# The last residual sum of two batches moved to TensorE, and one bf16 piece of the softmax shift computed instead of copied

## Chip, cores and metric

The kernel runs on one core of one Trainium2 chip. The metric is the device time of one execution in microseconds (us). Five engines work side by side: TensorE (PE in the rows; PEld is its weight load), VectorE (DVE), ScalarE (ACT), GpSimd (POOL) and SyncE (SP, which only starts DMAs here). They order themselves by semaphores.

## What is computed

One decoder layer over x of shape (4, 512, 256): a gated recurrence with an MLP, a causal cross attention with 16 heads of 16 features, and a mixture of 48 experts in which each expert picks its 64 best tokens. The parts that matter here are the softmax and the very end:

```python
scores = jnp.where(causal, jnp.einsum('bhqd,bhkd->bhqk', Q, K) * scale, -jnp.inf)
attn = jax.nn.softmax(scores, axis=-1)
...
vals, idx = jax.lax.top_k((xf @ Wr.T).T, cap)          # 48 experts, cap = 64 tokens each
y = expert(xf[idx]) * softmax(vals)[..., None]
out = jnp.zeros_like(xf).at[idx.reshape(-1)].add(y.reshape(-1, D))
x = _layernorm(x + out, axis=-1)                       # no scale, no shift
```

## The kernel before

The 2048 tokens lie in SBUF as 4 batches of 4 tiles of 128 tokens, each tile 128 x 256 in fp32. `X` and `Y` hold 16 such tiles each. The order of work on each engine is written out by hand; nothing is scheduled by a program.

**Attention.** It goes over batches, groups of 4 heads, and 4 slots within a group (`pe_slot`, `dve_slot`, `act_slot`, `pool_slot`). While TensorE, ScalarE and GpSimd work on the exponentials of one group, VectorE already takes the row maxima (line 1111) of the next one's scores. The softmax is shifted by the maximum of each row, and this shift enters the score matmul as extra rows of its operand in bf16. So that nothing is lost, `negate` (from line 1116) splits -m into three bf16 pieces `nst[..., 0..2]`: the first is bf16(-m) (line 1121), the rest `Mr` = -m - piece 0 in fp32 (line 1123), the second piece is `Mr` copied to bf16 (line 1126, a CAST), and the third is `Mr` - piece 1 (line 1128). The semaphore `mneg` counts them, and VectorE waits for its own previous instruction before each. TensorE turns the three pieces by 4 transposes (`minus_max`, line 1795), ScalarE copies them into the operand `QTs` (line 1473), and only then may the next group's shifted scores (line 1811) run. There are 16 groups, so `negate` runs 16 times. Beside it GpSimd masks the probabilities of each slot (line 796, 64 times, some 0.63 us each).

**The end.** The results of 22 of the 24 expert pairs are added to rows in DRAM, in four separate copies (`sums`): copies 2 and 3 take the odd pairs of the first 18 (the "odd sums"), copies 0 and 1 the others and the residual. The last two pairs are added by TensorE instead, by matmuls against 0/1 matrices (`kept_part`, line 2030, into PSUM at `final_sum`). For every batch the four copies come back by DMA: copies 2 and 3 into `apart_sums[0]` and `apart_sums[1]`, joined by VectorE (line 1313, semaphore `joined`); copy 1 into `Y` (line 666, semaphores `home1_in`) and copy 0 into `X` (line 667, `fin_in`), in the order Y, X of batch 0, then 1, 2, 3. Then GpSimd adds `apart_sums[0]` to `Y` (line 878, semaphore `three`), VectorE adds `Y` to `X` (`four`, line 1345, semaphore `fsum`), and for batches 1 to 3 TensorE adds `X` to the kept parts in PSUM, by a matmul of an identity (`join_part`, line 2035, two matmuls of 128x512 in fp32 for a batch, each of which is two rows of the trace; semaphore `fjoin`). Batch 0's kept part is added by VectorE (line 1360).

**The last norm.** For each batch VectorE takes mean and variance (`spread`: 4 BN_STATS, line 1351, and 4 BN_AGGR, line 1354), GpSimd makes the scale and shift from them in four small steps (lines 884 to 893), ScalarE applies them to 4 tiles (line 1583), and SP stores the batch (line 670). For batch 3 VectorE makes two of GpSimd's steps (lines 1371 and 1372), GpSimd the power and the shift (lines 897 and 900), VectorE normalises two tiles (line 1376) and ScalarE the other two (line 1588), which the ScalarE queue itself stores (line 1591) as the last transfer.

Of the kernel before, what the change touches and what calls it, by code (L numbers as in the profile page):

```python
# [10 lines left out]
ALU = mybir.AluOpType  # L11
# [4 lines left out]
B, T, D = 4, 512, 256  # L16
# [115 lines left out]
def build(nc, x, ctx_in, w_in, w_gate, w_out, coupling, w_mlp1, w_mlp2, w_q, w_kv, w_o, w_r,  # L132
# [7 lines left out]
    with stack:  # L140
        def sb(name, shape, dt=F32):
            return stack.enter_context(nc.sbuf_tensor(name, shape, dt))

        def sem(name):
            return stack.enter_context(nc.semaphore(name))

        def signal(name, per, unit=1):
            return Signal(sem(name), per, unit)
# [4 lines left out]
        def bank(n, k=1):  # L153
            return PS[:, n * 512:(n + k) * 512]

        X = sb("X", [P, B * TT, D])
# [20 lines left out]
        Mr = sb("Mr", [P, TT, GH])  # L177
# [7 lines left out]
        def carve(n):  # L185
# [38 lines left out]
              for n in range(2)]  # L224
# [31 lines left out]
                 for w in slot]  # L256

        apart_sums = [slot[n][:, 0:B * TT * D].rearrange("p (a d) -> p a d", d=D)
                      for n in (RING - 1, 0)]
# [109 lines left out]
        mneg = signal("mneg", NG * 4)  # L369
# [34 lines left out]
        joined = sem("joined")  # L404
# [12 lines left out]
        home1_in = [sem(f"home1_in{n}") for n in range(B)]  # L417
        fin_in = [sem(f"fin_in{n}") for n in range(B)]
        fsum = sem("fsum")
        three = sem("three")  # L420
# [257 lines left out]
        def _(pool):  # L678
# [162 lines left out]
            def rows_of(p, u):  # L841

                pool.tensor_copy(sidx[u % RING], jcol[:, bass.ds(p, 1)]).then_inc(six.s, 1)
# [24 lines left out]
            for p in range(NP - KEPT):  # L868
# [2 lines left out]
                    gather(p + RING, p % RING, again=True)  # L871
                if p + 1 < NP - KEPT:
                    rows_of(p + 1, p + 1)
            for b in range(B):
                tiles = slice(b * TT, (b + 1) * TT)
                pool.wait_ge(joined, b + 1)
                pool.wait_ge(home1_in[b], 16)
                pool.tensor_tensor(Y[:, tiles, :], Y[:, tiles, :], apart_sums[0][:, tiles, :],
                                   ALU.add).then_inc(three, 1)
            pool.wait_ge(three, B)  # L880
            for b in range(B - 1):
                tiles = slice(b * TT, (b + 1) * TT)
                pool.wait_ge(fvar, (b + 1) * TT)
# [20 lines left out]
        def _(dve):  # L904
# [211 lines left out]
            def negate(b, g):  # L1116

                m, d = Mx[:, g % 2], nst[:, g % 2]
                dve.wait_ge(mxs.s, mxs.now(b, NSH * (g + 1)))
                dve.wait_ge(ntp.s, ntp.now(b, g - 1) if g >= 2 else ntp.before(b, NG + g - 1))  # L1120
                dve.tensor_scalar(d[:, :, :, 0], m, -1.0, None, ALU.mult).then_inc(mneg.s, 1)
                dve.wait_ge(mneg.s, mneg.now(b, 4 * g + 1))
                dve.scalar_tensor_tensor(Mr[:], m, -1.0, d[:, :, :, 0], ALU.mult, ALU.subtract)\
                    .then_inc(mneg.s, 1)
                dve.wait_ge(mneg.s, mneg.now(b, 4 * g + 2))
                dve.tensor_copy(d[:, :, :, 1], Mr[:]).then_inc(mneg.s, 1)
                dve.wait_ge(mneg.s, mneg.now(b, 4 * g + 3))
                dve.tensor_tensor(d[:, :, :, 2], Mr[:], d[:, :, :, 1], ALU.subtract)\
                    .then_inc(mneg.s, 1)
# [63 lines left out]
            for share in SCORED:  # L1193
                for banks in share:
                    maxima((0, 0), banks)
            negate(0, 0)
            ln_out_norm(B - 1)
            slots(0, dve_slot, first=True)
# [141 lines left out]
            def four(b):  # L1340

                tiles = slice(b * TT, (b + 1) * TT)
                dve.wait_ge(fin_in[b], 16)
                dve.wait_ge(three, b + 1)
                dve.tensor_tensor(X[:, tiles, :], X[:, tiles, :], Y[:, tiles, :], ALU.add)\
                    .then_inc(fsum, 1)

            def spread(b, tile_of):

                for t in range(TT):  # L1350
                    dve.bn_stats(fstats[:, b * TT + t, :], tile_of(t)).then_inc(fstat, 1)
                for t in range(TT):
                    dve.wait_ge(fstat, b * TT + t + 1)
                    dve.bn_aggr(fmv[:, b * TT + t, :], fstats[:, b * TT + t, :]).then_inc(fvar, 1)
# [4 lines left out]
            x0 = X[:, 0:TT, :].rearrange("p t d -> p (t d)")  # L1359
            dve.tensor_tensor(x0, x0, bank(0, 2), ALU.add).then_inc(fsum, 1)  # L1360
            four(1)
            dve.wait_ge(fsum, 2)
            spread(0, lambda t: X[:, t, :])
            four(2)
            four(3)
            for b in range(1, B):
                dve.wait_ge(fjoin, b + 1)
                spread(b, lambda t: final_sum(b, t))
# [226 lines left out]
        def _(pe):  # L1595
# [79 lines left out]
            for v in range(2):  # L1675
                mm = pe.matmul(PS[:, v * D:(v + 1) * D], cb_s, wout_s[:, v, :],
                               start=True, stop=True)
# [355 lines left out]
            def join_part(b, n, part):  # L2033
                rows_of = slice(b * TT + 2 * n, b * TT + 2 * n + 2)
                return pe.matmul(bank(SUMS_IN[b][n]), ident[:],
                                 part[:, rows_of, :].rearrange("p t d -> p (t d)"),
                                 start=False, stop=True, skip_group_check=True)

            pe.wait_ge(offs, 3 + NPC)
            tokens(0, 0, 0)  # L2040
# [32 lines left out]
            for tile in range(B * TT):  # L2073
                mm = kept_part(NP - KEPT + 1, tile)
                if tile == TT - 1:
                    mm.then_inc(fjoin, 1)
            for b in range(1, B):
                pe.wait_ge(fsum, b + 2)
                for n in range(2):
                    mm = join_part(b, n, X)  # L2080
                mm.then_inc(fjoin, 1)
# [52 lines left out]
```

## Time and profile before

| | |
|---|---|
| median of 3 runs | 675.73 us (675.65 to 678.65) |
| profiled execution, its own time | 675.93 us |
| its span, first to last instruction | 674.2 us |
| TensorE busy | 590.0 us (88%) |
| VectorE busy | 374.1 us (55%) |
| ScalarE busy | 275.0 us (41%) |
| GpSimd busy | 197.5 us (29%) |

The rows below come from the profiled execution. Its own time lies 1.73 us over its span and 0.20 us over the median. Times in the rows count from the span's start. A row of the timeline gives start, length, engine, line and operation, output and input with their shapes, and in brackets how long the engine stood idle before it and what ended that. A row that merges several instructions (x4) spans from the start of the first to the end of the last.

### The profile page before, as it was taken

The numbers are of one execution on the slowest core, as the hardware profiler recorded it, in microseconds if no ns is written. First come the engines' busy times: TensorE is split into PE (matmuls) and PEld (weight loads), VectorE is DVE, ScalarE is ACT, GpSimd is POOL, SyncE is SP. The second block draws the span as 40 slices with busy tenths as digits, with TensorE's granted clock in tenths as the row PEclk, the third lists the DMA queues.
The fourth block names the chain that finished last, engine by engine and source line by source line (L and its number), as shares of the span: only waits on it lengthen the run. The fifth ranks groups of instructions, "written<-read, shape, count | busy, mean of one in ns | idle before, by whom it ended". The sixth has DMA issues, their size and how long they took to land.

```text
span 674.2 us, 11091 instructions
## 1 busy us (share of the span) xinstructions
PE 590.0 (88%) x3890; PEld 340.5 (51%) x3890; DVE 374.1 (55%) x786; ACT 275.0 (41%) x455; POOL 197.5 (29%) x237
## 2 busy tenths in 40 slices
PE   6999999999988889999998988770399999999993
PEld 3648567584744445554555544330145545554571
DVE  5853624143357757696778668149823333434645
ACT  3160341504207766566677656610043233333304
POOL 2343303133223111221312122210134444342355
PEclk9999999999989989999999989995699999999996
DMA  8794000010650173056214660129269999999873
GB/s 277 266 381 163 0 0 0 1 38 29 197 130 17 63 204 79 1 168 187 55 48 126 184 269 19 45 84 402 96 229 382 396 392 392 405 395 389 267 258 124
DMA packets 43713, 120.66 MB, mean 179 GB/s; under 512 B 6213, under 2 KB 28437, under 8 KB 40597
## 3 DMA queue, kind: packets, MB, share of 16 engines
q1 hardware_dynamic: 38372, 113.33, 46.5%
q0 software_dynamic: 4320, 6.03, 4.1%
q10 hardware_dynamic: 976, 0.73, 0.4%
q8 instruction: 25, 0.41, 0.2%
q14 instruction: 20, 0.16, 0.1%
HBM read 96.14 MB, written 21.83 MB: 175 GB/s over the span
## 4 chain that ended last, share of the span: by engine, by line
PE 74%; DVE 12%; ACT 7%; issue 4%; DMA 2%; POOL 1%; SPq 0%; POOLq 0%; DVEq 0%; ACTq 0%
PE PS L1988 12%; PE PS L1656 8%; PE PS L1665 8%; PE PS L1824 5%; PE PS L1744 4%; PE PS L1811 4%; PE PS L1785 4%; PE PS L2020 4%; PE PS L2001 3%; ACT arena L1473 2%; DVE Mx L1111 2%; PE PS L1763 2%; PE PS L1627 2%; PE PS L1644 2%; PE PS L1781 2%
## 5 line engine op out<-in xcount | busy, mean ns | idle before, releaser
L1111 DVE TENSOR_REDUCE Mx<-PS 128x1 f32<-128x384 f32 (+3 forms) x176 | 103.8, 634 | 40.6 <-PE PS L1785 39.4
L1485 ACT ACTIVATE arena<-PS 128x512 f32<-128x512 f32 (+1 forms) x176 | 90.6, 560 | 48.4 <-PE PS L1811 47.2
L796 POOL TENSOR_SCALAR_AFFINE_SELECT arena<-arena 128x512 f32<-128x512 f32 x64 | 40.6, 635 | 166.6 <-ACT arena L1485 166.6
L1811 PE MATMUL PS<-arena 108*128 108x512 bf16 (+3 forms) x256 | 62.9, 308 | 12.2 <-ACT arena L1473 5.6
L1785 PE MATMUL PS<-arena 96*128 96x128 bf16 (+3 forms) x256 | 63.8, 307 | 0.0
L1656 PE MATMUL PS<-arena 128*128 128x512 f32 x128 | 56.1, 593 | 3.2 <-ACT arena L1395 1.6
L1665 PE MATMUL PS<-arena 128*128 128x256 f32 x256 | 55.9, 379 | 0.0
L1602 PE MATMUL PS<-ident,identb 128*128 128x512 bf16 x82 | 23.8, 436 | 33.2 <-DVE Y L1236 29.4
L1665 PEld LDWEIGHTS PS<-arena 128*128 128x128 f32 x256 | 48.6, 190 | 6.6
L1557 ACT ACTIVATE X<-X 128x512 f32<-128x512 f32 x48 | 29.4, 630 | 53.1 <-DVE X L1285 53.1
L1278 DVE COPY X<-PS 128x512 f32<-128x512 f32 x24 | 16.6, 690 | 61.6 <-PE PS L1988 52.3
L1824 PE MATMUL PS<-arena 128*32 128x128 f32 (+3 forms) x512 | 47.6, 444 | 1.0 <-POOL arena L796 1.0
L1781 PE MATMUL PS<-causal,identb 128*128 128x128 bf16 (+2 forms) x176 | 44.5, 253 | 3.8 <-DVE X L1024 1.7
L1473 ACT ACTIVATE arena<-PS 12x1024 bf16<-12x1024 bf16 x32 | 30.8, 1008 | 40.5 <-PE PS L1795 40.4
L1988 PE MATMUL PS<-ring_a,X 128*64 128x512 f32 x192 | 43.8, 598 | 0.5 <-ACT X L1546 0.5
L1988 PE MATMUL PS<-arena,X 128*64 128x512 f32 x192 | 43.8, 598 | 0.0
L1811 PEld LDWEIGHTS PS<-arena 108*128 108x128 bf16 x256 | 21.8, 98 | 40.4 <-ACT arena L1485 14.0
L1656 PEld LDWEIGHTS PS<-arena 128*128 128x128 f32 x128 | 24.2, 190 | 32.5 <-issue 31.9
L1395 ACT ACTIVATE arena<-PS,vec 128x512 f32<-128x512 f32 x16 | 11.4, 774 | 67.9 <-PE PS L1611 67.9
L1285 DVE TENSOR_TENSOR X<-PS,Y 128x512 f32<-128x512 f32 x48 | 31.0, 685 | 10.4 <-PE PS L2001 9.3
L854 POOL DMA_INDIRECT sums<-row x14 | 22.3, 1593 | 47.8 <-DVE row L1296 47.8
L712 POOL TENSOR_SCALAR ve<-mv 128x4 f32<-128x4 f32 x16 | 3.7, 229 | 106.2 <-DVE mv L923 97.4
(209 smaller groups left out, 986.7 us busy)
## 6 DMA issues: line engine op xcount, KB each, us to landing
ring_a<-experts SPq DMA_DIRECT2D x12, 2048.0 KB
arena<-experts SPq DMA_DIRECT2D x12, 2048.0 KB, 16.8
arena<-pieces SPq DMA_DIRECT2D x192, 64.0 KB, 2.3
ring_a<-experts SPq DMA_DIRECT2D x12, 512.0 KB, 8.9
sums<-zrow SPq DMA_DIRECT2D x3, 2048.0 KB, 21.1
arena<-experts SPq DMA_DIRECT2D x12, 512.0 KB, 18.9
pieces<-arena SPq DMA_DIRECT2D x4, 768.0 KB, 3.8
pieces<-ring_a SPq DMA_DIRECT2D x4, 768.0 KB, 3.7
```

The lines of the kernel that those rows point to most:

```text
L796: pool.affine_select(out=pb[j % 2][:, :, 0:P], in_=pb[j % 2][:, :, 0:P], compare_op=ALU.is_ge, fill=0.0, base=0, pattern=[[0, GH], [1, P]] ...
L1111: dve.tensor_reduce(Mx[:, g % 2, i, heads[0]:heads[-1] + 1], bank(score_banks[(g * NSH + u) % 3])[:, 0:len(heads) * w] .rearrange("p (h n) ...
L1285: dve.tensor_tensor(hb[:, a * 512:(a + 1) * 512].rearrange("p (c n) -> p c n", c=8), bank(3 + a).rearrange("p (c n) -> p c n", c=8), b1_s[ ...
L1473: act.activation(QTs[SK:SX, GH * g + 2 * m:GH * g + 2 * m + 2, :], wide(spare(0).bitcast(BF16)[SK:SX, 0:T], 2), ACT.Copy)\
L1485: act.activation(pb[j % 2][:, heads[0]:heads[-1] + 1, 0:w], bank(exp_banks[(g * NSH + n) % 2])[:, 0:len(heads) * w] .rearrange("p (h n) -> ...
L1656: mm = pe.matmul(bank(HIDDEN[m % 4]), wm1_s[:, k, m * P:(m + 1) * P], xT2[:, k, :], start=(k == 0), stop=(k == KT - 1))
L1665: mm = pe.matmul(PS[:, 6 * 512 + t * D:6 * 512 + (t + 1) * D], hid[:, m, t * P:(t + 1) * P], wm2_s[:, m, :], start=(m == 0), stop=(m == MT ...
L1781: pe.matmul(o[:, 0:len(heads) * w].rearrange("p (h n) -> p h n", h=len(heads)) [:, :, i * P:w], identb[:], wide(causal[:], len(heads)), st ...
L1785: mm = pe.matmul(o[:, a * w:(a + 1) * w], QTs[0:SK, g * GH + h, i * P:(i + 1) * P], KTs[0:SK, g * GH + h, 0:w], start=False, stop=True, sk ...
L1811: mm = pe.matmul(bank(exp_banks[(g * NSH + n) % 2])[:, a * w:(a + 1) * w], KTs[0:SX, g * GH + h, j * P:(j + 1) * P], QTs[0:SX, g * GH + h, ...
L1824: mm = pe.matmul(bank(6)[VW * h:VW * (h + 1), j * P:T], Vb[:, j, g * GH + h, :], pb[j % 2][:, h, 0:T - j * P], start=(j == 0), stop=(j == ...
L1988: mm = pe.matmul(bank(1 + n)[CAP * e:CAP * (e + 1), :], xgT[:, k, CAP * e:CAP * (e + 1)], w1_of[u][:, e, k, n * 512:(n + 1) * 512], start= ...
```

## The change

It has two parts. In `negate` the second piece is no longer the copy of `Mr` but is computed again from the maxima and the first piece, rounded to bf16 on the way out; the wait ahead of it goes. At the end, GpSimd adds the odd sums to `Y` for batches 0 and 1 alone. For batches 2 and 3 VectorE adds `Y` to `X` as soon as both have landed, and TensorE adds the odd sums to PSUM by four more identity matmuls, which stand ahead of all its other joins. VectorE also does `four(2)` and `four(3)` before the statistics of batch 0 rather than after them.

```diff
@@ GpSimd, the end
-            for b in range(B):
+            for b in range(2):
                 tiles = slice(b * TT, (b + 1) * TT)
                 pool.wait_ge(joined, b + 1)
                 pool.wait_ge(home1_in[b], 16)
                 pool.tensor_tensor(Y[:, tiles, :], Y[:, tiles, :], apart_sums[0][:, tiles, :],
                                    ALU.add).then_inc(three, 1)
-            pool.wait_ge(three, B)
+            pool.wait_ge(three, 2)
@@ VectorE, negate
-                dve.wait_ge(mneg.s, mneg.now(b, 4 * g + 2))
-                dve.tensor_copy(d[:, :, :, 1], Mr[:]).then_inc(mneg.s, 1)
+                dve.scalar_tensor_tensor(d[:, :, :, 1], m, -1.0, d[:, :, :, 0], ALU.mult,
+                                         ALU.subtract).then_inc(mneg.s, 1)
@@ VectorE, four
-                dve.wait_ge(three, b + 1)
+                if b < 2:
+                    dve.wait_ge(three, b + 1)
+                else:
+                    dve.wait_ge(home1_in[b], 16)
@@ VectorE, the end
             four(1)
+            four(2)
+            four(3)
             dve.wait_ge(fsum, 2)
             spread(0, lambda t: X[:, t, :])
-            four(2)
-            four(3)
@@ TensorE, join_part and the end
-                                 start=False, stop=True, skip_group_check=True)
+                                 start=False, stop=(part is X), skip_group_check=True)
...
+            pe.wait_ge(joined, B)
+            for b in range(2, B):
+                for n in range(2):
+                    join_part(b, n, apart_sums[0])
             for b in range(1, B):
                 pe.wait_ge(fsum, b + 2)
```

On VectorE, at the end of the program, stood these rows after the last odd-sum join (`X<-X,Y` is `four`, `row` holds the statistics):

```order
532 L1345 TENSOR_TENSOR X<-X,Y 128x1024 [waits three,fin_in0]
533 L1360 TENSOR_TENSOR X<-X,PS 128x1024 [waits fsum,fjoin]
534 L1345 TENSOR_TENSOR X<-X,Y 128x1024 [waits three,fin_in1]
535 L1351 BN_STATS row<-X 128x6 [waits fsum]
536 L1351 BN_STATS row<-X 128x6 x3
537 L1354 BN_AGGR row<-row 128x2 [waits fstat] x4
538 L1345 TENSOR_TENSOR X<-X,Y 128x1024 [waits three,fin_in2]
539 L1345 TENSOR_TENSOR X<-X,Y 128x1024 [waits three,fin_in3]
540 L1351 BN_STATS row<-PS 128x6 [waits fjoin]
```

And these stand there now (lines are 3 higher):

```order
532 L1348 TENSOR_TENSOR X<-X,Y 128x1024 [waits three,fin_in0]
533 L1363 TENSOR_TENSOR X<-X,PS 128x1024 [waits fsum,fjoin]
534 L1348 TENSOR_TENSOR X<-X,Y 128x1024 [waits three,fin_in1]
535 L1348 TENSOR_TENSOR X<-X,Y 128x1024 [waits home1_in2,fin_in2]
536 L1348 TENSOR_TENSOR X<-X,Y 128x1024 [waits home1_in3,fin_in3]
537 L1354 BN_STATS row<-X 128x6 [waits fsum]
538 L1354 BN_STATS row<-X 128x6 x3
539 L1357 BN_AGGR row<-row 128x2 [waits fstat] x4
540 L1354 BN_STATS row<-PS 128x6 [waits fjoin]
```

Two additions moved ahead of batch 0's statistics, and they wait for the last two DMAs instead of GpSimd.

On TensorE the last rows before were the kept parts and six joins:

```order
1236 L2030 MATMUL PS<-row,ring_a 128x256 x15
1237 L2035 MATMUL PS<-X,ident 128x512 [waits fsum]
1238 L2035 MATMUL PS<-X,ident 128x512
1239 L2035 MATMUL PS<-X,ident 128x512 [waits fsum]
1240 L2035 MATMUL PS<-X,ident 128x512
```

Now the four matmuls of the odd sums (`arena`) stand between them:

```order
1236 L2033 MATMUL PS<-row,ring_a 128x256 x15
1237 L2038 MATMUL PS<-arena,ident 128x512 [waits joined]
1238 L2038 MATMUL PS<-arena,ident 128x512 x3
1239 L2038 MATMUL PS<-X,ident 128x512 [waits fsum]
1240 L2038 MATMUL PS<-X,ident 128x512
```

The joins of `X` are the same six as before, each four matmuls later in the queue.

## Rows read from the trace of the kernel before

**Rows 1.** Chain that ended last, end of the program: start us, length us, what.

```profile
644.67 8.96 DMA Y<-sums
...
656.44 3.29 DVE X L1345
...
659.77 6.55 PE PS L2035 x8
...
666.34 1.42 DVE row L1351 x4
```

**Rows 2.** Windows: length, busy PE, PEld, DVE, ACT, POOL, clock granted, DMA share, GB/s.

```profile
654.20:656.20 2.00, 1.97 (x5) 0.66 (x4) 1.53 (x8) 0.00 (x0) 2.00 (x1) 1.00 0.60 246
656.20:659.77 3.57, 0.00 (x0) 0.00 (x0) 3.33 (x2) 0.00 (x0) 3.48 (x3) 0.85 0.01 6
659.77:663.00 3.23, 3.23 (x4) 1.52 (x5) 2.70 (x9) 0.58 (x2) 2.73 (x6) 0.50 0.00 0
```

**Rows 3.** Timeline, TensorE, kept parts and the first joins.

```profile
642.04 12.35 PE L2030 MATMUL PS<-row,ring_a 128*128 128x256 f32 x56
...
654.23 1.94 PE L2035 MATMUL PS<-X,ident 128*128 128x512 f32 x4
```

**Rows 4.** Timeline of the other engines in the last 28 us.

```profile
646.44 0.44 SPq L667 DMA_DIRECT2D X<-sums  x1
...
652.91 1.23 DVE L1345 TENSOR_TENSOR X<-X,Y 128x1024 f32<-128x1024 f32 x1 [1.00 <-POOL Y L878]
...
654.05 1.40 DVE L1351 BATCH_NORM_STATS2 row<-X 128x6 f32<-128x256 f32 x4
...
655.36 0.36 DVE L1354 BATCH_NORM_AGGREGATE row<-row 128x2 f32<-128x6 f32 x4
...
662.11 0.35 DVE L1354 BATCH_NORM_AGGREGATE row<-row 128x2 f32<-128x6 f32 x4
662.42 2.08 ACT L1583 ACTIVATE X<-X,row 128x256 f32<-128x256 f32 x4 [22.00 <-POOL row L893]
...
662.55 0.23 POOL L884 TENSOR_SCALAR row<-row 128x4 f32<-128x4 f32 x1 [0.16 <-DVE row L1354]
...
664.26 0.24 POOL L893 TENSOR_SCALAR row<-row 128x4 f32<-128x4 f32 x1
...
664.54 1.93 ACT L1583 ACTIVATE X<-PS,row 128x256 f32<-128x256 f32 x4
...
670.80 0.41 ACTq L1591 DMA_DIRECT2D out<-X  x1
```

**Rows 5.** DMA issues of `X`, batches 2 and 3: KB, us from issue to landing.

```profile
X<-sums SPq DMA_DIRECT2D x1, 512.0 KB, 9.5
...
X<-sums SPq DMA_DIRECT2D x1, 512.0 KB, 11.0
```

**Rows 6.** Timeline, the negation of one group, and two rows of another.

```profile
215.22 0.64 POOL L796 TENSOR_SCALAR_AFFINE_SELECT arena<-arena 128x512 f32<-128x512 f32 x1
215.34 0.54 DVE L1123 SCALAR_TENSOR_TENSOR Mr<-Mx,nst 128x16 f32<-128x16 f32 x1
...
232.14 0.17 DVE L1123 SCALAR_TENSOR_TENSOR Mr<-Mx,nst 128x16 f32<-128x16 f32 x1
232.24 0.63 POOL L796 TENSOR_SCALAR_AFFINE_SELECT arena<-arena 128x512 f32<-128x512 f32 x1 [1.32 <-ACT arena L1485]
232.35 0.57 DVE L1126 CAST nst<-Mr 128x16 bf16<-128x16 f32 x1
232.95 0.19 DVE L1128 TENSOR_TENSOR nst<-Mr,nst 128x16 bf16<-128x16 f32 x1
...
233.19 0.22 PE L1795 MATMUL PS<-identb,nst 128*12 128x128 bf16 x1 [1.80 <-DVE nst L1128]
```

**Rows 7.** The instructions of line 1126: ns min/median/max, first and last start.

```profile
L1126 DVE CAST nst<-Mr x16: 181/566/568, 200.9 to 422.8; 128x16 bf16<-128x16 f32 x16
```

**Rows 8.** Waits: TensorE's for the third piece, us in total, times, longest.

```profile
PE PS L1795 <- DVE nst L1128: 9.3, 6, 3.0
```

## Prediction

> **What bounds the kernel now.** I read the chain of waits first. TensorE carries most of it, and both parts of the change touch short stretches in which TensorE stands still: the very end, and sixteen places in the attention. So each is costed in its own stretch.
>
> The end first [rows 1]. The reader should see a relay. The DMA of `Y` for batch 2 lands at 653.63. GpSimd adds the odd sums, VectorE's addition follows (3.29 us), then TensorE's joins of batches 2 and 3 (6.55 us), the statistics of batch 3 from 666.34, and the last scale and store. Three things in it are slow. The addition takes 3.29 us where the same one for batch 1 takes 1.23 [rows 4], because GpSimd is adding at that time. TensorE is idle from 656.2 to 659.77, and afterwards its clock is 0.50, that is 1.2 GHz, where it was 1.00 before the pause [rows 2]. And so its eight rows take 6.55 us, some 0.86 us apart; four of the same kind took 1.94 us at the full clock [rows 3], some 0.45 apart.
>
> Then the attention. TensorE waits six times for the third piece of the negated maxima, 9.3 us in all [rows 8]; in the other ten groups it still has other work when the piece comes, or filler matmuls, or waits for something else. In five of the six the group looks like the one at 232 [rows 6]: the CAST takes 0.57 us instead of 0.18, the common case over all groups [rows 7]. It starts 0.11 us after GpSimd's mask (line 796, 0.63 us) and ends 0.05 us after it. The sixth, at 395, is the longest wait of the six; its CAST is a short one, as in the group at 215, where the earlier instructions are held instead.
>
> **The end, step by step.** TensorE's queue gets four matmuls, eight rows. The odd sums are joined long before, so no row waits. The kept parts end at 654.2 [rows 3] and twenty rows follow without a gap: 8 for the odd sums, 4 for batch 1, 4 for batch 2, 4 for batch 3. At 0.45 us each and about 0.15 for the last to drain, batch 1 is joined at 659.8, batch 2 at 661.6, batch 3 at 663.4. Before, batch 3 was joined at 666.3. I take 0.45 because TensorE is busy without pause from 642 on, at clock 1.00 [rows 2]; the other bound is 0.86, priced as a rival below.
>
> VectorE: `four(2)` and `four(3)` no longer meet GpSimd, so 1.22 us each instead of 3.29 and 1.21. But the second needs `X` of batch 3. That DMA is issued at 646.44 and lands 11.0 us later, at 657.4 [rows 4, 5]; that of batch 2, 9.5 us after its issue, comes at 654.9. Before, nobody waited for either. So `four(2)` runs at 655 to 656.2 and `four(3)` from 657.5 to 658.7. Only then comes batch 0's statistics, which stood at 654.05 before. They take 1.67 us (654.05 to 655.72) [rows 4]; the next instruction starts some 0.08 us before the last one ends. So they end at about 660.3, and I call this time e. The other three batches need 1.62 us each: 661.9, 663.5, 665.2. TensorE's joins are ready just in time for each. Batch 3's statistics thus start at 663.6 instead of 666.34, 2.7 us earlier.
>
> GpSimd and ScalarE do not give all of this through. GpSimd is free of its last two additions, but batch 0's statistics now end at 660.3 instead of 655.7. From batch 1 before: statistics end at 662.46, GpSimd's four steps run from 662.55 to 664.50, ScalarE starts at 664.54 [rows 4]; 2.08 us in all. So ScalarE starts on batch 0 at e + 2.08 = 662.4, which is just where it started before. It then needs 2.08 us for batch 0, 1.95 for batch 1 and 1.95 for batch 2 (1.93 and a gap), with GpSimd's 1.95 for each keeping pace, and comes to batch 3 at 668.4. Its two tiles take 1.02 us, and the last store is issued at 669.45. Before it was issued at 670.80 [rows 4]. What follows it stays as it is. **The end gains 1.35 us**; ScalarE is the one that is late next.
>
> **The negation, step by step.** The new instruction reads two operands in SBUF, as line 1123 does. It waits for nothing but its turn. An instruction that follows without a wait starts about 0.09 us before the one ahead ends (652.91 + 1.23 against 654.05) [rows 4]. So it starts 0.09 us after line 1123's start, not 0.21 after it as the CAST does, and that is 0.01 us before GpSimd's mask starts. Two outcomes are possible, and here lies the choice.
>
> If it is through before the mask takes hold, it ends at 0.27 after line 1123's start. The last piece, two operands in SBUF as well, then meets the mask in its place, and ends when the mask does, at 0.77 or so (mask end 0.73, plus the 0.02 to 0.05 us by which both blocked instructions of rows 6 outlast it). Before, it ended at 1.00. That is 0.22 us in each of five groups. If the mask comes first, the new instruction is held like line 1123 at 215.34, which took 0.54 us and not 0.17 [rows 6]. It then ends where the CAST ended, and the gain is nothing. I take the first: the mask at 232.24 began while line 1123 was still running, and took 0.63 us, as long as one without a VectorE instruction beside it, so an instruction on GpSimd seems to take hold some time after its recorded start. The margin is a hundredth of a microsecond, so this is a weak choice. In the sixth group the saved wait and the overlap give some 0.12 us. **The negation gains 5 x 0.22 + 0.12 = 1.2 us**, bounds 0.1 and 1.2. It reaches the end since TensorE, ScalarE and again TensorE (lines 1795, 1473, 1811) follow each other directly there. The other ten groups gain nothing: TensorE's own work covers them. No DMA or queue lies behind it.
>
> The Trainium skill (SBUF — State Buffer, § Who interferes with whom) says that a VectorE instruction with two SBUF inputs contends with a GpSimd instruction that reads SBUF, as a cast in a two-port mode does, and that whichever is issued first holds the shared ports for the whole instruction. The row at 215.34 agrees on the first point; the mask reads SBUF. So the page speaks against the idea that computing in place of copying escapes GpSimd: it moves only the order. By the page the case is decided by who starts first, which would give 1.2 us if the new instruction does and 0.1 if not.
>
> **Sum.** Against the profiled execution's own 675.93 us: 675.93 - 1.35 - 1.2 = 673.4. That execution lies 0.2 us over the median, within what the runs differ by. A measurement of this kernel can tell about 0.5%, 3.4 us, from no change: under 672.35 is faster, over 679.1 slower.
>
> **The rivals.**
> *A: the computed piece is held too* (the change doesn't do what it says). For it: 0.01 us of margin, and line 1123 at 215.34. Against it: the mask's late hold. Only 0.1 us is left of the negation: 674.5.
> *B: the end gains more.* `X` of batch 3 may land earlier; the DMA engines were nearly empty in its last 1.2 us (share 0.01) [rows 2], so a few late packets decide. With e 1.4 us earlier, TensorE's join of batch 1 at 659.8 becomes the limit, and ScalarE reaches batch 3 at 667.5 and not 668.4: another 1.0 us, 672.4.
> *C: it lands later.* Everything from e on shifts with it. 1.4 us later, at 658.8, the end gains nothing: 674.7. To be slower than before on the whole it would have to be 2.6 us late. Nothing in the profile asks for that, but this transfer was hidden before and isn't now.
> *D: slower.* TensorE's clock is at the low level during the joins. Twenty rows of 0.86 us from 654.2 put batch 3's join at 671.45. From the start of its statistics to the end of the span it is 7.86 us (666.34 to 674.2), then 1.73 to the execution's time: 681.0, less 1.2 for the negation, 679.8. It decides from 0.60 us a row on, where the join comes at 666.3 as before. Against it: the clock fell only after a pause of 3.6 us, and here there is none, since `X` of each batch is ready before TensorE comes to it (654.1, 656.2, 658.7 against 657.8, 659.7, 661.5).
>
> **How the numbers follow.** The forecast, 673.4 us, 0.50; A 0.24 (674.5); B 0.12 (672.4, half of it under the 0.5% line); C 0.09 (674.7, seldom more than 676); D 0.05 (679.8). The range 672.2 to 675.3 takes in A, most of B and C, and the bounds of the negation; it leaves out D and the tails of B and C. Faster: half of B and a tail of the forecast, 0.12. Slower: D, 0.05. The same: 0.83.
>
> **What would show it.** Right: four rows of about 0.45 us apart for each batch on TensorE without a gap and clock 1.00 up to 663; `four(3)` starting at its DMA's landing near 657.4 and taking 1.2 us; ScalarE busy without a gap from 662.4 to 669.4, less the negation's gain before it; the new instruction 0.17 us long and the last piece about 0.5 us long in groups like that at 232, with TensorE's wait 0.2 us shorter. Wrong: the new instruction at 0.6 us (A); gaps on ScalarE between batches; a clock of 0.50 in the joins (D); a landing of `X` far from 657.4 (B, C).

## The result and the profile after

The changed kernel takes 673.88 us (median of 20 runs, 671.58 to 677.98) where the kernel before takes 676.34 (20 runs, 674.98 to 681.22). The ratio is 0.9968, with a 95% interval of 0.9953 to 0.9983: 2.2 us faster, between 1.1 and 3.2. The profiled execution took 673.53 us with a span of 671.8, 2.4 us less than the one of before. It is no change by the 0.5% bound, as forecast (673.4), but the sum comes out for partly other reasons.

The chain of the changed kernel at the end (start us, length us, what) answers to [rows 1]:

```profile
644.75 11.07 DMA X<-sums
...
655.84 1.22 DVE X L1348
...
657.07 1.32 DVE row L1354 x4
...
659.16 1.06 POOL row L887
...
660.90 0.24 POOL row L884
...
662.94 0.24 POOL row L884
...
664.65 0.25 POOL row L893
...
664.93 1.94 ACT X L1586 x4
666.87 0.91 ACT X L1591 x2
```

The relay is another one. No TensorE row is left in it. It begins with the last load of `X`, which nobody waited for before, and goes over batch 0's statistics and GpSimd's small steps for batches 0, 1 and 2 (they begin at 658.83, 660.90 and 662.94) to ScalarE. The timeline shows TensorE and ScalarE beside it ([rows 3, 4]):

```profile
652.74 3.60 PE L2038 MATMUL PS<-arena,ident 128*128 128x512 f32 x8
...
655.84 1.22 DVE L1348 TENSOR_TENSOR X<-X,Y 128x1024 f32<-128x1024 f32 x1 [1.26 <-DMA X<-sums]
656.18 5.31 PE L2038 MATMUL PS<-X,ident 128*128 128x512 f32 x12
...
660.86 2.07 ACT L1586 ACTIVATE X<-X,row 128x256 f32<-128x256 f32 x4 [21.93 <-POOL row L893]
...
662.89 3.97 ACT L1586 ACTIVATE X<-PS,row 128x256 f32<-128x256 f32 x8
...
667.81 0.41 ACTq L1594 DMA_DIRECT2D out<-X  x1
```

And the windows (columns as in [rows 2]) show the clock at 1.00 through all twenty rows:

```profile
652.60:656.00 3.40, 3.40 (x10) 1.64 (x9) 1.38 (x2) 0.00 (x0) 0.00 (x0) 1.00 0.36 147
656.00:661.50 5.50, 5.49 (x13) 2.09 (x11) 5.50 (x22) 0.64 (x2) 2.25 (x6) 1.00 0.00 0
```

The reader should see twenty rows in 8.8 us without a gap, the addition of batch 3 back at 1.22 us, and ScalarE without a gap of over 0.1 us from 660.86 on. Its last activation ends at 667.77, 0.04 us before the last store is issued.

For the negation, the same group as in [rows 6], timeline of the changed kernel, and below it TensorE's waits for the third piece (us in total, times, longest), as [rows 8]:

```profile
232.36 0.18 DVE L1123 SCALAR_TENSOR_TENSOR Mr<-Mx,nst 128x16 f32<-128x16 f32 x1
232.46 0.18 DVE L1125 SCALAR_TENSOR_TENSOR nst<-Mx,nst 128x16 bf16<-128x16 f32 x1
232.47 0.66 POOL L796 TENSOR_SCALAR_AFFINE_SELECT arena<-arena 128x512 f32<-128x512 f32 x1 [1.31 <-ACT arena L1488]
232.67 0.49 DVE L1128 TENSOR_TENSOR nst<-Mr,nst 128x16 bf16<-128x16 f32 x1
...
233.22 0.22 PE L1798 MATMUL PS<-identb,nst 128*12 128x128 bf16 x1 [1.61 <-DVE nst L1128]
```

```profile
PE PS L1798 <- DVE nst L1128: 8.2, 6, 2.8
```

The computed piece starts 0.01 us before the mask and takes 0.18 us; the third piece is held instead, 0.49 us. The mask takes 0.66 us where it took 0.63. The third piece ends 0.80 us after line 1123's start, where it was 1.00. The waits fall by 1.1 us.

**How the end is measured below.** Between executions the end moves as a whole, because the loads of `Y` and `X` wait for the last scatter to land and for VectorE's last product (line 1296), whichever is later: the first load of `Y` is issued 0.6 to 2.6 us after the first kept-part row. Counted from that first load, to the last store's issue it is 27.9 us before (642.88 to 670.80) and 26.6 after (641.18 to 667.81); from the issue to the span's end 3.4 and 4.0; together 31.3 and 30.6. **The end gains 0.7 us**, not 1.35. The sum of the two parts repeats to within 0.2 us in every trace with the same end. The parts by themselves do not: the kernel before with fillers (below) has 27.4 and 4.0.

The reason is that the span's end does not hang on the last store's issue but on that of the store of batch 2 (line 670), two stores ahead of it. Here it is in the kernel before, in the changed one, and in the kernel before with fillers:

```profile
669.33 0.38 SPq L670 DMA_DIRECT2D out<-X  x1
```

```profile
666.89 0.38 SPq L670 DMA_DIRECT2D out<-X  x1
```

```profile
672.00 0.38 SPq L670 DMA_DIRECT2D out<-X  x1
```

The spans end at 674.2, 671.8 and 676.9, so it is 4.9 us from there to the end each time, and 4.8 to 5.0 us in all thirteen traces of this document that store everything, although the last store is issued 1.47, 0.92 and 0.92 us after this one, and up to 1.83 us after it in the others. For much of that time the DMA engines are full; a window of the changed kernel (columns as in [rows 2]):

```profile
669.00:670.50 1.50, 0.00 (x0) 0.00 (x0) 0.00 (x0) 0.00 (x0) 0.00 (x0) 0.50 1.01 349
```

Counted from the first load, batch 2's store moved from 26.45 to 25.71 us. These are the 0.7 us.

### The profile page after: what moved, and what is told of

Read it like the earlier page. It is cut to its first block, busy times and chain, and to the rows that moved or that the text cites. A ratio compares the mean times of both kernels' runs of the same rounds, so it can differ in the third digit from the quotient of the medians.

```text
span 671.8 us, 11103 instructions
## 1 busy us (share of the span) xinstructions
PE 590.8 (88%) x3898; PEld 341.6 (51%) x3898; DVE 370.2 (55%) x786; ACT 275.0 (41%) x455; POOL 190.7 (28%) x235
## 4 chain that ended last, share of the span: by engine, by line
PE 74%; DVE 11%; ACT 7%; issue 3%; DMA 3%; POOL 1%; SPq 0%; DVEq 0%; ACTq 0%; POOLq 0%
PE PS L1991 13%; PE PS L1659 8%; PE PS L1668 8%; PE PS L1827 4%; PE PS L1747 4%; PE PS L1814 4%; PE PS L1788 4%; PE PS L2023 4%; PE PS L2004 4%; ACT arena L1476 2%; PE PS L1766 2%; PE PS L1630 2%; DVE Mx L1111 2%; PE PS L1647 2%; PE PS L1784 2%
## 5 line engine op out<-in xcount | busy, mean ns | idle before, releaser
L1285 DVE TENSOR_TENSOR X<-PS,Y 128x512 f32<-128x512 f32 x48 | 31.0, 686 | 10.5 <-PE PS L2004 9.3
## 6 DMA issues: line engine op xcount, KB each, us to landing
arena<-experts SPq DMA_DIRECT2D x12, 2048.0 KB, 17.2
arena<-experts SPq DMA_DIRECT2D x12, 512.0 KB, 16.4
```

The lines of the kernel that those rows point to most:

```text
L1285: dve.tensor_tensor(hb[:, a * 512:(a + 1) * 512].rearrange("p (c n) -> p c n", c=8), bank(3 + a).rearrange("p (c n) -> p c n", c=8), b1_s[ ...
```

## The experiments

Times are medians. Each ratio is to runs of the kernel before on the same chip, whose medians were 676.07 us (beside negation only, end only, wait kept and batch 0 first), 676.70 (beside changed again, TensorE pause, less stored and interleaved), 676.24 (beside the first three filled runs) and 676.95 (beside the last). The ratios are estimated from the runs of both kernels and differ from the quotient of the medians by up to 0.2%. "Load to issue" runs from the first load of `Y` to the last store's issue, "to end" from there to the span's end. "Interval (3,1)" is the time from the transposes of group 1 of batch 3 to those of the group after it, of which more below. "Waits" are TensorE's for the third piece.

| run | us | ratio [95%] | load to issue, to end | waits | interval (3,1) |
|---|---|---|---|---|---|
| before | 676.34 | 1 | 27.92, 3.40 | 9.3 | 14.84 |
| changed | 673.88 | 0.9968 [0.9953, 0.9983] | 26.63, 3.99 | 8.2 | 16.51 |
| changed again | 675.65 | 0.9965 [0.9937, 0.9994] | 26.58, 3.97 | 9.2 | 16.41 |
| negation only | 675.25 | 0.9970 [0.9942, 0.9997] | 28.01, 3.34 | 9.2 | 16.44 |
| end only | 676.36 | 1.0007 [0.9984, 1.0030] | 26.70, 4.01 | 10.5 | 14.87 |
| computed, wait kept | 675.67 (one) | | 26.80, 3.95 | 10.5 | 14.90 |
| TensorE pause | 679.35 (one) | | 32.41, 3.97 | 9.2 | 15.07 |
| less stored | 673.44 (one) | | 26.53, 2.87 | 9.2 | 16.50 |
| batch 0 first | 672.82 | 0.9943 [0.9920, 0.9966] | 25.62, 4.04 | 9.3 | 16.50 |
| interleaved | 672.33 | 0.9925 [0.9899, 0.9951] | 24.76, 3.06 | 9.2 | 16.55 |
| changed, filled | 674.20 | 0.9969 [0.9946, 0.9992] | 26.57, 3.97 | 5.0 | 14.55 |
| before, filled | 677.52 | 1.0010 [0.9990, 1.0030] | 27.36, 3.98 | 8.5 | 14.73 |
| interleaved, filled | 669.67 | 0.9894 [0.9862, 0.9926] | 24.76, 3.11 | 3.5 | 14.55 |
| the same, waits in old order | 668.85 | 0.9876 [0.9845, 0.9908] | 24.62, 3.00 | 5.6 | 14.55 |

(The waits are 9.2 or 10.5 where a seventh one, in the first group, is counted: 1.0 and 1.1 us, by chance of the clock before it. Like with like, the computed piece saves 1.1 to 1.3 us. The last four rows can't be compared with the others in this column, since the fillers fill part of the wait and the order of two waits decides which of them it is put down to.)

**The negation alone.** The first part of the change in the kernel before.

```diff
-                dve.wait_ge(mneg.s, mneg.now(b, 4 * g + 2))
-                dve.tensor_copy(d[:, :, :, 1], Mr[:]).then_inc(mneg.s, 1)
+                dve.scalar_tensor_tensor(d[:, :, :, 1], m, -1.0, d[:, :, :, 0], ALU.mult,
+                                         ALU.subtract).then_inc(mneg.s, 1)
```

> The kernel before with the new second piece alone; the end is the old one. Theory: the computed piece takes hold before GpSimd's mask and lasts 0.18 us, the third piece is held by the mask instead (0.49 us) in the groups that look like the one at 232, and TensorE's waits for the third piece fall from 9.3 to about 8.2 us. From the first of the 56 kept-part rows to the last store's issue it stays at 28.8 us, as before. On the clock about 1.1 us less than before (ratio 0.998), too little for a verdict. Rival, that the attention gains more than TensorE's waits show (the two traces differ by 1.5 us ahead of the kept parts): then the start of the kept parts moves by 1.5 us or more in this run too.

The piece took 0.18 us and the third 0.49, the waits 9.2 us. The end kept its 28.0 us from the first load; the 28.8 us from the kept-part row that I had expected were 30.6, since the scatter landed 1.8 us later in this execution, which is why the load is the better mark. The ratio is 0.9970 with 1.1 us expected and an interval of 0.2 to 3.9 us: in agreement, and no more. The rival asked for an earlier start of the kept parts; they started later (643.42 against 642.04), so the 1.5 us by which the first two traces differ there are not the negation's.

**The end alone.** The changed kernel with the old copy and its wait (the diff above, reversed).

> The changed kernel with the old copy in the negation; the new end alone. Theory: from the first of the 56 kept-part rows to the last store's issue 27.3 us (28.8 before), to the end of the span 31.2 us (32.2 before), so the end is worth 0.9 us and not 1.5; TensorE's waits for the third piece are 9.3 us as before. Ratio to before about 0.9985. Rival, that the shorter end has to do with the negation or with the clock of that one execution: then the 27.3 us do not come back.

26.70 and 4.01 us: the shorter end came back, and the waits are those of before. In the timed runs it could not be seen (between 1.1 us faster and 2.0 slower), which fits 0.7 us.

**Start or kind.** The computed piece with the old wait ahead of it.

```diff
+                dve.wait_ge(mneg.s, mneg.now(b, 4 * g + 2))
                 dve.scalar_tensor_tensor(d[:, :, :, 1], m, -1.0, d[:, :, :, 0], ALU.mult,
                                          ALU.subtract).then_inc(mneg.s, 1)
```

> The changed kernel with the computed second piece, but with the old wait for the previous instruction kept ahead of it, so that it starts some 0.12 us later. Theory: what counts is whether it starts before GpSimd's mask, not what kind of instruction it is; it now starts 0.11 us after the mask and takes 0.57 us in eleven groups, the third piece takes 0.19 us, and TensorE's waits are 9.3 us again. Rival, that the copy was slow for its kind (a cast) and a computed piece isn't held: then it takes 0.18 us at either start.

The same group in this run's timeline:

```profile
232.43 0.18 DVE L1123 SCALAR_TENSOR_TENSOR Mr<-Mx,nst 128x16 f32<-128x16 f32 x1
232.53 0.64 POOL L796 TENSOR_SCALAR_AFFINE_SELECT arena<-arena 128x512 f32<-128x512 f32 x1 [1.31 <-ACT arena L1489]
232.64 0.56 DVE L1126 SCALAR_TENSOR_TENSOR nst<-Mx,nst 128x16 bf16<-128x16 f32 x1
233.24 0.19 DVE L1129 TENSOR_TENSOR nst<-Mr,nst 128x16 bf16<-128x16 f32 x1
```

Starting 0.11 us after the mask, the computed piece takes 0.56 us, as the copy did. So the gain of the negation is the missing wait, and nothing of it the kind of instruction. The Trainium skill (SBUF — State Buffer, § Who interferes with whom) says that the one issued first holds the shared ports for the whole instruction; both starts agree with it, 0.01 us ahead of the mask and 0.11 behind.

**A pause on TensorE.** It waits for the last addition ahead of all joins.

```diff
             pe.wait_ge(joined, B)
+            pe.wait_ge(fsum, B + 1)
```

> The changed kernel, but TensorE waits ahead of all ten joins until the last addition of VectorE is done, so it pauses for about 4.5 us after the kept parts. Theory, as in rival D of the prediction: the granted clock goes to 0.50 after such a pause, and the twenty rows stand about 0.86 us apart and take some 17 us instead of 8.9. The last store is then issued about 37 us after the first kept-part row (4.5 for the pause and 8 for the clock, less what ScalarE had in hand), 10 us later than in the changed kernel. Rival, that the half clock of the old end came from something else (the end of the DMA load, say): then the rows stay 0.43 us apart, and the pause costs its 4.5 us at most.

Timeline and windows of TensorE:

```profile
657.00 6.07 PE L2038 MATMUL PS<-arena,ident 128*128 128x512 f32 x8 [4.17 <-DVE X L1348]
...
662.91 5.31 PE L2038 MATMUL PS<-X,ident 128*128 128x512 f32 x12
```

```profile
657.00:662.50 5.50, 5.50 (x8) 2.37 (x9) 1.45 (x8) 1.86 (x4) 1.74 (x4) 0.56 0.00 0
662.50:668.00 5.50, 5.50 (x14) 2.26 (x12) 3.16 (x14) 0.21 (x1) 1.26 (x2) 1.00 0.28 95
```

Half right. After a pause of 4.2 us the clock is at its low level (0.56 on average) and the first rows stand 0.86 us apart, but it comes back while TensorE works, and the last twelve rows take 5.31 us, as without the pause. The last issue is 5.8 us later, not 10. So the old end's slow joins came from the pause. Rival D was priced too high: after this pause the twenty rows took 11.2 us (657.00 to 668.22), where it put down 17.2.

**Less stored.** Only one of batch 2's four tiles is stored; the result lacks the other three.

```diff
-                sp.dma_start(out_v[:, b * TT:(b + 1) * TT, :], X[:, b * TT:(b + 1) * TT, :])\
-                    .then_inc(stored, 16)
+                n = TT if b < 2 else TT // 4
+                sp.dma_start(out_v[:, b * TT:b * TT + n, :], X[:, b * TT:b * TT + n, :])\
+                    .then_inc(stored, 16)
```

> The changed kernel storing only the first of the four tiles of batch 2 (the other three tiles of it are not stored), so 384 KB less among the last stores. Theory: the last three stores (1 MB) are now issued so close together that the DMA rate of some 345 GB/s sets when they land, 3.6 us after the last issue and not 3.0 as before; with 384 KB less the last one lands 3.0 us after its issue again, the issue itself stays at 26.6 us after the first load of Y, and the span's end comes 0.6 us earlier. Rival, that the two stores of batch 3 slow each other or that landing is late for another reason: then 3.6 us stay.

DMA issues, KB and us to landing: of the kernel before, of the changed one, and of this run.

```profile
out<-X ACTq DMA_DIRECT2D x1, 256.0 KB, 3.0
```

```profile
out<-X ACTq DMA_DIRECT2D x1, 256.0 KB, 3.6
```

```profile
out<-X ACTq DMA_DIRECT2D x1, 256.0 KB, 2.5
```

The issue stayed at 26.53 us, and the last store landed 2.5 us after it, so the end came 1.1 us earlier and not 0.6. From batch 2's store to the span's end it is 3.8 us instead of 4.9, and 384 KB at the 349 GB/s of the window above are an estimated 1.1 us. So what follows batch 2's store is the time that the last three stores need together, 1 MB; issuing the last of them sooner gains nothing. The 3.0 us of the kernel before were not free of it either.

**Batch 0 first.** The two additions stand behind the statistics again; the rest of the change stays.

```diff
             four(1)
-            four(2)
-            four(3)
             dve.wait_ge(fsum, 2)
             spread(0, lambda t: X[:, t, :])
+            four(2)
+            four(3)
```

> The changed kernel, but the statistics of batch 0 stand ahead of the additions of batches 2 and 3 again. Theory: they were put behind the landing of the last DMA of X, and from there VectorE, GpSimd and ScalarE follow each other without a gap; ahead of it, ScalarE does batch 0 early and the end hangs on TensorE's join of batch 1. From the first kept-part row to the last store's issue about 26.0 us instead of 27.3, the span's end 1.2 to 1.3 us earlier. Ratio to before about 0.995 to 0.996. Rival, that TensorE's joins or the landing itself set the end whatever the order: then 27.3 us stay.

```profile
659.55 1.42 DVE L1354 BATCH_NORM_STATS2 row<-PS 128x6 f32<-128x256 f32 x4 [1.07 <-PE PS L2038]
...
663.32 3.99 ACT L1586 ACTIVATE X<-PS,row 128x256 f32<-128x256 f32 x8 [2.34 <-POOL row L893]
```

26.25 us from the kept-part row (26.0 expected, 27.3 in the changed kernel) and 1.0 us less from the first load on: the reordering in the change cost 1.0 us. Now ScalarE has a gap of 2.34 us, and batch 1's statistics wait for TensorE's join. The last stores are as crowded as in the changed kernel (4.04), and batch 2's is issued 24.70 us after the first load (25.71 there).

**Interleaved joins.** On TensorE batch 1's join stands first and the odd sums go with their batch; `four(3)` stands behind batch 1's statistics.

```diff
             for b in range(1, B):
                 dve.wait_ge(fjoin, b + 1)
                 spread(b, lambda t: final_sum(b, t))
+                if b == 1:
+                    four(3)
@@
-            pe.wait_ge(joined, B)
-            for b in range(2, B):
-                for n in range(2):
-                    join_part(b, n, apart_sums[0])
             for b in range(1, B):
+                if b >= 2:
+                    pe.wait_ge(joined, b + 1)
+                    for n in range(2):
+                        join_part(b, n, apart_sums[0])
                 pe.wait_ge(fsum, b + 2)
```

> From the variant with batch 0's statistics first: on TensorE the join of batch 1 stands first, then odd sums and join of batch 2, then those of batch 3; on VectorE the last addition stands after batch 1's statistics. Same instructions, other order. Theory: the joins were what batches 1 to 3 waited for; batch 1 is joined 3.5 us earlier, batch 2 1.7 us earlier, batch 3 at the same time. The last store is issued about 25.2 us after the first kept-part row (26.2 in the variant, 27.3 in the changed kernel), the stores spread out, and the last lands 3.0 us after its issue: the span's end 1.5 us before that of the variant, 2.5 us before the changed kernel's. Ratio to before 0.991 to 0.993. Rival, that batch 3's join, which doesn't move, sets the end in the variant already: then 26.2 us stay and only the landing gains.

Last issue 24.76 us after the first load, and 3.06 from there: 27.8 where the changed kernel has 30.6, 2.8 us less at the same instruction count. From the kept-part row it was 26.1, not 25.2; the scatter was 0.7 us later, and TensorE waited 0.4 us for VectorE's sum of batch 1. Batch 2's store is issued 22.93 us after the first load, and these are the 2.8 us. VectorE now waits for batch 3's join, which does not move:

```profile
663.49 1.43 DVE L1354 BATCH_NORM_STATS2 row<-PS 128x6 f32<-128x256 f32 x4 [1.73 <-PE PS L2039]
```

**The changed kernel again.**

> The changed kernel unaltered, on this chip beside the others. Theory: 26.6 us from the first load of Y to the last store's issue, that one landing 3.6 us later; the row of the computed piece 0.18 us; a ratio to before of 0.997. Rival, that what the first trace showed of the end was of that one execution: then the 26.6 us differ by over 0.3.

26.58 and 3.97 us, ratio 0.9965: the end is not of one execution. Its median lies 1.8 us over the first one's, though; a median of this kernel alone tells little.

**What happened to the negation's gain.** Laying the sixteen transposes of each trace beside each other shows where time goes in the attention. In most groups the computed piece is ahead, by 0.2 us where TensorE waits (14.02 against 14.21 us, 13.19 against 13.38) and 0.12 where it doesn't quite. But after group (3, 1), in which TensorE stands still for 2.8 to 3.0 us, six of seven traces with the computed piece ahead of the mask and no filler take 16.4 to 16.55 us to the next transposes, and all three with the late piece 14.84 to 14.90. The windows from 390 to 408 us show the clock, of the kernel before and of the changed one (columns as in [rows 2]):

```profile
390.00:408.00 18.00, 14.86 (x114) 8.47 (x112) 11.61 (x21) 9.66 (x17) 5.43 (x6) 0.91 0.50 210
```

```profile
390.00:408.00 18.00, 14.84 (x99) 8.99 (x100) 10.57 (x20) 9.09 (x16) 4.02 (x5) 0.81 0.35 149
```

With 0.50 as the low level, a mean of 0.91 over 18 us is some 3.4 us of it, and one of 0.81 some 6.8. So it is in all of the three and of the six; the seventh has 3.4 us and 15.07. Three runs asked whether the pause is the cause: six filler matmuls ahead of the wait, in the changed kernel, in the kernel before and in the interleaved one (which has three more in each of the groups (0, 2) and (0, 3)). The wait itself moves behind the one that `take` issues.

```diff
-                pe.wait_ge(mneg.s, mneg.now(b, 4 * (g + 1)))
                 o = take(0, nte, nte.now(b, 2 * g + 2)).bitcast(BF16)
+                run_idle({(3, 1): 6}.get((b, g), 0), 5)
+                pe.wait_ge(mneg.s, mneg.now(b, 4 * (g + 1)))
```

> The changed kernel with six filler matmuls (about 2.6 us, their result is not used) on TensorE ahead of its longest wait for the third piece, in group (3, 1), which is 2.84 us long. In six of seven traces with the computed piece TensorE's clock is 0.50 for 6.8 us right after that wait, in all three with the copy for 3.4 us, and from that group's transposes to the next one's it takes 16.5 us against 14.9. Theory: the pause brings the fall of the clock, and the negation's gain of some 1.4 us in the other groups is given back there. Filled, the clock stays at 1.00, the interval falls to 13.4 us or so, and the kernel gains 1.5 to 3 us over the changed one: ratio to before 0.993. Rival, that the fall there has nothing to do with the pause: then the interval stays at 16.5 us and the ratio at 0.997.

> The kernel before with the same six filler matmuls. Theory: the 3.4 us of half clock after the wait go, the interval falls from 14.9 to 13.5 us, and the kernel gains 1.4 us: ratio 0.998. If the computed piece makes the fall longer (16.5 against 14.9 us), the difference between this run's interval and that of the filled changed kernel is then 0.1 us only, the negation's own gain there. Rival as above: 14.9 us stay.

> The variant with the interleaved joins, with filler matmuls ahead of three waits for the third piece (three of 0.43 us in groups (0, 2) and (0, 3), where the wait is 1.61 us, six in group (3, 1)). Theory: as above, and the short falls of the clock around 234 to 258 us, which other traces show after those two waits, go too. Ratio to before 0.988 to 0.990, the best so far (0.9925 without fillers). Rival: the fillers change nothing, 0.9925 stays.

The same window in the filled changed kernel:

```profile
390.00:408.00 18.00, 14.90 (x120) 9.02 (x122) 11.82 (x24) 9.17 (x16) 5.56 (x7) 1.00 0.40 168
```

The clock stays at 1.00 there in all three. The interval falls to 14.55 us with the computed piece and 14.73 with the copy. Three of my numbers were off. It doesn't fall to 13.4: at the full clock TensorE waits 1.55 us for ScalarE there, so the 3.4 us of low clock in the kernel before had cost only 0.15 us, while the 6.8 us cost 2.0. And the filled changed kernel was no faster in the timed runs than the unfilled one (0.9969 against 0.9968): 2.0 us gained in the trace are not seen in the medians, whose intervals are 1.5 us wide to each side and which contain 0.1 us lost in most groups to the new order of the two waits. And the filled kernel before, put at 0.998, came out at 1.0010 [0.9990, 1.0030]: its trace has 6.8 us of low clock around 253 us instead. That trace shows one thing about the end as well. Its eight joins took 5.40 us instead of 6.53, since the clock was low for 3.4 us of them and not for 5.7, and the last store was issued 0.6 us earlier than in the kernel before (27.36 against 27.92). The end gained nothing by it (31.3 both times), as batch 2's store stayed at 26.44 us.

The filled interleaved variant was the fastest so far, 0.9894. What its fillers in groups (0, 2) and (0, 3) add is not shown: the filled changed kernel, which has none there, has no low clock between 203 and 450 us either.

**The last one.** As the one before, with the waits in their old order wherever nothing is filled.

```diff
+                idle = {(0, 2): 3, (0, 3): 3, (3, 1): 6}.get((b, g))
+                if idle is None:
+                    pe.wait_ge(mneg.s, mneg.now(b, 4 * (g + 1)))
                 o = take(0, nte, nte.now(b, 2 * g + 2)).bitcast(BF16)
+                if idle is not None:
+                    run_idle(idle, 5)
+                    pe.wait_ge(mneg.s, mneg.now(b, 4 * (g + 1)))
```

> The interleaved variant with the same three fillers, but the order of the two waits ahead of the transposes is left as it was in the thirteen other groups (in the filled variants the wait for the third piece had come to stand behind the one for the PSUM bank everywhere). Theory: that order costs 0.1 us in each of some seven groups (16.2 against 16.0 us from the second to the third group, 14.1 against 14.0 further on), so this one is 0.6 us faster in the attention than the filled variant; the end is as there, 24.8 us from the first load of Y to the last issue and 3.1 us from there to the span's end. Ratio to before about 0.989. Rival, that the fillers themselves cost that: then the intervals stay at 16.1 and 14.1 us.

Groups without filler are back at the changed kernel's intervals (14.02 us in those like [rows 6]), and from the first to the last transposes it is 218.66 us (219.02 with the other order), 0.36 us less where I had expected 0.6. 668.85 us, 0.9876 [0.9845, 0.9908]: 8 us faster than before and clear of the 0.5% bound. It is the lowest median of all, though its interval overlaps with that of the filled variant before it.

## Why the prediction was right, and where it was not

- **TensorE's joins.** Right: no gap, clock 1.00, 0.43 us a row (0.45 taken). Batch 3 was joined 20.9 us after the first kept-part row; I had 21.4.
- **The last load of `X` sets batch 0's statistics.** Right: `four(3)` starts with its landing, 11.1 us after its issue (11.0 taken); in every trace the landing lies 10.9 to 11.2 us behind the issue. e was 18.1 us after the kept-part row, I had 18.3.
- **ScalarE is late next.** Right in time, not in who is late. From the first load to the last issue it is 1.3 us less, I had 1.35, and from e to the last issue 9.15 us, as forecast. But the chain goes over GpSimd's steps for three batches, 2.04 to 2.07 us each where I had 1.95, and ScalarE starts on batches 1 and 2 as GpSimd's steps for them end, with a gap of 0.1 us ahead of batch 2. What GpSimd took longer, ScalarE made up for at batch 3; that the sum agrees to a hundredth is luck.
- **"What follows it stays as it is."** This step failed. I counted to the last store's issue and left the 3.4 us behind it as they were; it took 4.0 us. The span's end hangs on batch 2's store, which is issued 4.9 us ahead of it in both kernels, and that one came 0.7 us earlier, not 1.35; storing less of it shortened the 4.9 us to 3.8. That is 0.6 us of the 1.35: the end gains 0.7.
- **The negation.** Right in mechanism and size: ahead of the mask by 0.01 us, 0.20 us in each of the five groups (0.22 taken), 1.1 us of TensorE's waits (1.2 taken). The choice was weak, as said, but the start ahead of the mask came in all ten traces with the piece unhindered, so it was no luck of one execution; the run with the wait kept has what rival A describes, a piece that is held, and the gain was gone. The other ten groups were put at nothing. In three of them TensorE had waited 0.2 us each for VectorE's line 1075, 0.7 us in all; these waits are gone too, and the intervals that end at two of them are 0.12 us shorter.
- **What no step had:** the clock in group (3, 1). Within the traces it takes back 1.6 us, more than the negation brings, in six of seven. The measured 2.2 us (1.1 to 3.2) are 0.7 for the end plus 1.5 for the attention, so in the timed runs as a whole the negation seems to keep more than these traces show. How often the long fall comes in them, and why the medians of the filled run don't show its 2.0 us, stays open.
- **The profiled pair agrees with 673.4 partly by chance.** The kept parts start 1.5 us earlier in it. The kernel before has its clock low around 253 us in its trace (2.1 us more from group 3 to group 4 than in the changed one), the changed one around 397 (1.7 us more). The first of these falls comes with either negation in other traces (it is there in the changed kernel again, and not in the run of the end alone); the long one around 397 came only with the computed piece.
- **The rivals.** B and C did not come: the landing is steady after its issue, and what varies, the issue itself, moves the old end as well. D's premise, a low clock after a pause, is right, but its price was too high, since in the run with the pause the clock was full again after some 5 us of work.

## What to carry to other kernels

Follow a shortened chain to the last byte stored, and look for the store from which on the DMA engines are full: here the last 1 MB took 4.9 us from the issue of batch 2's store, although the last store's issue moved closer to it, and that took nearly half of the gain. When work leaves an engine, order what remains by who waits for it; the same instructions in another order were worth 2.8 us here, four times the change's own end. Where TensorE's clock falls after waits, as here, look at it right behind every long wait before you trust a gain ahead of it, and compare intervals within traces, since medians of 12 to 20 runs left 1 to 2 us open.

## What the runs showed that I had not expected

- A gain of 0.2 us came with a start 0.01 us ahead of another engine's instruction and was gone with one 0.11 us behind it (nothing between was tried), and it holds in every trace: the offset of line 1125 to the mask is the same in all groups of the kind.
- A pause of 2.8 us on TensorE is followed by 3.4 or 6.8 us at the low clock, and shortening that pause from 2.95 to 2.84 us went with the longer one in six of seven traces. With six filler matmuls in it the clock stayed at 1.00, although TensorE then stood still twice for some 1.55 us, for the third piece and for ScalarE behind it.
- After 4.2 us of pause the clock was low for some 5 us of steady work and then full again, in the middle of the joins.
- The two waits ahead of four transposes cost 0.1 us more a group in one order than in the other.
